# Four-layer graph network: fused mask and maximum, split first load, half-group last step, new engine orders

**Profile.** How to read it: one execution, slowest core, us unless ns; L and a number is a source line. 1 busy time by engine, 2 the same in 40 slices (tenths; PEclk the granted TensorE clock), 3 DMA queues, 4 the chain that set the end, 5 groups by cost and what they waited for, 6 DMA issues and landing times.

```text
span 257.2 us, 5390 instructions; the slowest of 8 cores (253.5 to 257.2 us)
## 1 busy us (share of the span) xinstructions
PE 236.3 (92%) x1661; PEld 157.4 (61%) x1661; DVE 221.5 (86%) x495; ACT 209.1 (81%) x550; POOL 126.5 (49%) x148
## 2 busy tenths in 40 slices
PE   7597869899999999999999999999999999999962
PEld 2593636676758787669987575655564555545531
DVE  1158997999999999999979898999888969899695
ACT  5467999898999999899993979799977778776840
POOL 5434564487986649769944746025305011051130
PEclk9779997999999999999999999999999999999995
DMA  5887000000000000000000000000000000000005
GB/s 141 208 151 190 3 0 0 3 1 0 4 1 3 0 4 0 0 4 0 4 0 1 3 0 3 0 3 1 1 0 3 0 3 0 3 0 1 3 1 163
DMA packets 9917, 5.80 MB, mean 23 GB/s; under 512 B 289, under 2 KB 9761, under 8 KB 9890
## 3 DMA queue, kind: packets, MB, share of 16 engines
q1 hardware_dynamic: 7778, 4.42, 7.5%
q10 hardware_dynamic: 2112, 1.05, 1.3%
HBM read 4.42 MB, written 1.05 MB: 21 GB/s over the span
## 4 chain that ended last, share of the span: by engine, by line
PE 58%; DVE 19%; issue 8%; DMA 4%; SPq 4%; ACT 3%; POOL 2%; DVEq 1%; POOLq 1%; ACTq 0%
PE banks L484 11%; PE banks L486 11%; PE banks L485 11%; PE banks L626 8%; DMA xw<-in_x 4%; DVE negmax L1299 4%; PE banks L615 3%; DVE logit L1288 3%; PE banks L700 3%; PE banks L734 3%; PE banks L721 2%; SPq L453 2%; DVE u_t L1330 2%; PE banks L679 2%; PE banks L668 1%
## 5 line engine op out<-in xcount | busy, mean ns | idle before, releaser
L889 ACT ACTIVATE prob<-prob,negmax 128x128 f32<-128x128 f32 x128 | 49.4, 392 | 0.5 <-DVE negmax L1302 0.4
L1096 POOL TENSOR_TENSOR prob<-prob,rowinv 128x512 f32<-128x512 f32 x31 | 32.3, 1061 | 21.5 <-DVE rowinv L1317 21.5
L626 PE MATMUL banks<-u_t,probT 128*128 128x128 f32 x256 | 32.0, 279 | 0.0
L626 PEld LDWEIGHTS banks<-u_t,probT 128*128 128x128 f32 x256 | 30.5, 195 | 1.3 <-DVE probT L1323 0.6
L889 ACT ACTIVATION_READ_ACCUMULATOR prob<-prob,negmax 128x1 f32 x128 | 24.5, 191 | 0.0
L484 PE MATMUL banks<-agg_hi_t,wih_hi 128*128 128x512 f16 x60 | 22.7, 379 | 0.6 <-DVE agg_lo_t L1410 0.6
L485 PE MATMUL banks<-hs_lo,whh_hi 128*128 128x512 f16 x60 | 22.7, 379 | 0.0
L486 PE MATMUL banks<-hs_hi,whh_lo 128*128 128x512 f16 x60 | 22.7, 379 | 0.0
L484 PE MATMUL banks<-hs_hi,whh_hi 128*128 128x512 f16 x60 | 22.7, 379 | 0.0
L486 PE MATMUL banks<-agg_hi_t,wih_lo 128*128 128x512 f16 x60 | 22.7, 379 | 0.0
L485 PE MATMUL banks<-agg_lo_t,wih_hi 128*128 128x512 f16 x60 | 22.7, 379 | 0.0
(11 more groups left out here) (212 smaller groups left out, 674.8 us busy)
## 6 DMA issues: line engine op xcount, KB each, us to landing
xw<-in_x SPq DMA_DIRECT2D x4, 256.0 KB, 9.4
fc_sb<-in_fc SPq DMA_DIRECT2D x2, 512.0 KB, 8.1
...
```

Source lines behind the costliest of these rows:

```text
L626: last = mm(bank_of(st)[:, 0:D], probT[:, b % RPT, cols(h)], u_t[:, b % RU, cols(h)], start=(h == 0), stop=(h == HEADS - 1))
L889: a.activation(prob[:, b % RP, cols(h)], prob[:, b % RP, cols(h)], ACT.Exp, bias=negmax[:, b % RP, h:h + 1], accum_out=rowsum[:, b % RP, h ...
L1096: p.tensor_tensor(four(prob[:, b % RP, c]), four(prob[:, b % RP, c]), rowinv[:, b % RP, 4 * half:4 * half + 4].unsqueeze(2) .broadcast_to( ...
```

**Old kernel.**

| what | value |
|---|---|
| time, median of 3 runs | 260.21 us |
| time of the profiled execution | 259.31 us |
| its span, slowest core | 257.2 us |
| TensorE (PE) busy | 236.3 us, 92% |
| vector engine (DVE) busy | 221.5 us, 86% |
| scalar engine (ACT) busy | 209.1 us, 81% |
| GpSimd (POOL) busy | 126.5 us, 49% |
| PE busy, 20 to 30 us and 30 to 40 us | 8.59 and 6.39 of 10 us |
| PE busy, 170 to 190 us | 19.99 of 20 us |
| DVE busy, 30 to 40 us | 9.84 of 10 us |
| granted TensorE clock, 10 to 20 us | 0.69 |

**Computes.**

```python
# layer 0, per graph (128 nodes, 128 features, 8 heads)
feat = (h @ fc_w + fc_b)                        # 8 heads of 128
logits = q + k.T                                # 128 x 128 per head
masked = logits + (1 - adj) * -1e9
masked = leaky_relu(masked, 0.01)
out = sigmoid(concat(softmax(masked) @ feat) @ fp_w + fp_b + h)
# layer 3, five times
m = h @ weight[l]; agg = A.T @ m
r, z = sigmoid(i_r + h_r), sigmoid(i_z + h_z)
n = tanh(i_n + r * h_n)
h = (1 - z) * n + z * h
```

**Modification.** The first weight load comes in two halves with a signal each, the row load goes ahead of it, one scalar moves from the broadcast load into the weight pack, and the broadcast load goes behind the third load of x. The mask and the maximum become one instruction per head, eight for a block, that writes the negated masked logits and the minimum of each head; the leaky function and the exponential take the sign back. The last of the 20 recurrent steps becomes two steps of two graphs each, and the output goes in five parts, each placed in the lists after its group has finished. The lists of all four engines are new. Of them the beginnings and ends are shown here.

```diff
+FINISHED = [g for layer, g in GRU_STEPS if layer == LAYERS - 1]
+LAST = len(GRU_STEPS) - 1
+GRU_STEPS.append(GRU_STEPS[LAST])
+def graphs_of(s):
+    return range(GB) if s < LAST else range(GB // 2) if s == LAST else range(GB // 2, GB)
+def part_of(s):
+    return slice(graphs_of(s)[0] * N, (graphs_of(s)[-1] + 1) * N)
+def leaves(k):
+    return FINISHED[min(k, S - 1)], graphs_of(0 if k < S - 1 else LAST + k - S + 1)
...
     "tensor": """
-        PH:0@0 PQ@0 HT:0,0@1 PG:0@2 PG:1@3 PB@4 KQ:0@1 U:0@0,3 U:1@2,0 PS@1 S:0@4,5 S:1@6,7 HT:0,1@3 PO@2 PW:0@0
+        PH:0@0 PB@1 PQ@1 HT:0,0@0 PG:0@2 PG:1@3 KQ:0@1 PS@0 ADJ:0@4 PO@2 HT:0,1@3 S:0@6,7 U:0@2,5 S:1@0,1 PW:0@2
...
-        AG:18@4 GH:18@2 GH:19@5 AG:19@3 GR:18@6 GR:19@4 GI:18@6 GI:19@7 GU:18@4 GU:19@6 XT:0@7 PH:1@5 XT:1@7 XT:2@6
-        XT:3@5
+        GR:15@3 GI:15@0 GR:16@2 GU:15@1 GI:16@0 GH:16@3 T:17@1 XT:0@2 GU:16@5 AG:17@3 GH:17@4 T:18@0 GR:17@1 AG:18@3
+        GU:17@2 GI:17@0 GR:18@3 GH:18@2 GI:18@0 T:19@3 GU:18@1 AG:19@0 AG:20@3 XT:1@2 GH:19@4 GR:19@5 GR:20@3 GH:20@1
+        GI:19@2 GI:20@5 GU:19@3 GU:20@4 XT:2@5 XT:3@4 XT:4@5
...
     "vector": """
-        LN:0,0 AL:0 AE:0 LN:0,1 AL:1 HT:0,0 AM:1 PQ PG:0 PE PG:1 LN:0,2 KQ:0 KB:0,1 U:0,1 S:0 S:1 SM:0 LN:0,3 HT:0,1
+        LN:0,0 LN:0,1 HT:0,0 PQ AE:0 AL:0 PG:0 AE:1 PE KQ:0 PG:1 LN:0,2 PS S:0 HT:0,1 SM:0 S:1 S:2 LN:0,3 SM:1 SM:2
...
-        LO:16 GM:17 GI:17 AG:18 AG:19 GM:18 ZD:17 GM:19 GI:18 GI:19 DF:18 DF:19 ZD:18 ZD:19 XT:0 HW:18 XT:1 XT:2 XT:3
+        LO:15 AG:17 XT:0 HW:16 AG:18 GM:17 GI:17 DF:17 GM:18 GI:18 HW:17 AG:19 AG:20 XT:1 GM:19 GM:20 GI:19 GI:20
+        DF:19 DF:20 ZD:19 ZD:20 XT:2 XT:3 XT:4
...
-                sp.dma_start(fc_sb[:, 0], fc_pack[0].rearrange("h p d -> p h d")).then_inc(fc_loaded.sem, 16)
                 sp.dma_start(row_sb[:, :], row_pack).then_inc(row_loaded.sem, 16)
+                for half in range(2):
+                    sp.dma_start(fc_sb[:, 0, 4 * half:4 * half + 4], fc_pack[0, 4 * half:4 * half + 4].rearrange("h p d -> p h d"))\
+                        .then_inc(fc_loaded[half].sem, 16)
...
-                sp.dma_start(spread_sb[:, :], spread_pack.partition_broadcast(128)).then_inc(spread_loaded.sem, 16)
                 load_x(2)
+                sp.dma_start(b2_sb, spread_pack.partition_broadcast(128)).then_inc(spread_loaded.sem, 16)
...
-                        v.tensor_tensor(logit[:, b % RT, :].rearrange("p (h j) -> p h j", h=HEADS),
-                                        two_banks(st).rearrange("p (h j) -> p h j", h=HEADS),
-                                        l0_mask[:, g % 2, cols(j)].unsqueeze(1).broadcast_to([128, HEADS, N]), ALU.add)\
-                            .then_inc(s_masked.sem, 1)
...
+                        for h in range(HEADS):
+                            last = v.tensor_tensor_reduce(logit[:, b % RT, cols(h)], two_banks(st)[:, cols(h)],
+                                                          l0_mask[:, g % 2, cols(j)], -1.0, 3e38, ALU.add, ALU.min,
+                                                          negmax[:, b % RP, h:h + 1])
+                        last.then_inc(s_masked.sem, 1)
...
-                        v.tensor_reduce(m, t.rearrange("p (h j) -> p h j", h=HEADS), AX.X, ALU.max, negate=True)\
-                            .then_inc(s_max.sem, 1)
-                        dve.wait_ge(*s_max.at(b))
                         v.scalar_tensor_tensor(m, m, 0.01, m, ALU.mult, ALU.min).then_inc(s_negmax.sem, 1)
```

More of the change, by code:

```diff
@@ L32 @@
 AT_MASK = AT_BHH + 3
-WEIGHT_COLS = AT_MASK + B
+AT_EPS = AT_MASK + B
+WEIGHT_COLS = AT_EPS + 1
 RHN = (2, 1, 1, 4)
@@ L45, with last_of @@
 SIGMOID_FROM = 6
+FINISHED = [g for layer, g in GRU_STEPS if layer == LAYERS - 1]
[7 more added lines that the diff above has]
+    return FINISHED[min(k, S - 1)], graphs_of(0 if k < S - 1 else LAST + k - S + 1)
+def last_of(k):
+    return sum(len(leaves(i)[1]) for i in range(k + 1)) - 1
 WARM_UP = (12,3)
@@ L91 @@
[L91 to L100, removed]
@@ new lines @@
+        PW:4@2 PT:4@1,6 PT:5@7,4 O:4@1 S:9@6,7 U:5@5,1 U:6@4,5 O:5@1 HT:1,0@3 U:7@4,0 PT:6@6,5 D1:0@3 HT:0,3@0
+        S:10@6,7 O:6@4 U:8@3,1 V1:0@4 PT:7@5,6 PT:8@7,2 KQ:3@0 PT1:0@7 U:9@6,1 O1:0@7 O:7@4 S:11@6,7 S:12@2,3 PT:9@0,4
+        O:8@5 U:10@6,4 U:11@7,0 Z:0@1 S:13@2,3 PT:10@7,0 O:9@6 U:12@4,7 O:10@0 HT:1,1@6 H:0@1,5 PT:11@2,3 D1:1@6 Y:0@2
+        O:11@6 S:14@2,3 S:15@0,1 U:13@5,6 PT1:1@7 V1:1@5 U:14@4,2 PT:12@5,7 HT3:0@6 U:15@4,2 O1:1@6 HT:1,2@5 AG:0@3
+        O:12@0 PT:13@1,6 GI:0@0 D1:2@5 GH:0@3 GR:0@4 GU:0@1 O:13@5 Z:1@4 V1:2@3 PT1:2@6 PT:14@2,0 H:1@4,1 O1:2@5
@@ new lines @@
+        PT:15@4,1 Y:1@3 O:14@0 O:15@1 T:1@0 GH:1@3 Z:2@1 AG:1@2 HT3:1@0 GR:1@4 GU:1@0 AG:2@4 GI:1@5 HT:1,3@3 H:2@1,5
+        GH:2@4 D1:3@0 V1:3@1 Y:2@4 GR:2@5 T:3@4 PT1:3@1 GI:2@0 O1:3@1 GH:3@0 AG:3@4 GU:2@5 HT3:2@1 GR:3@3 GI:3@4
+        GU:3@5 PH:1@3 Z:3@2 T:4@3 GH:4@5 H:3@2,4 AG:4@3 AG:5@2 Y:3@4 GH:5@5 GR:4@3 T:7@5 GR:5@4 GU:4@2 HT3:3@3 GI:4@4
+        GI:5@5 AG:6@3 GU:5@2 AG:7@5 GR:6@4 GI:6@3 GH:6@5 GH:7@2 GU:6@0 GR:7@4 GI:7@3 T:8@5 GU:7@0 AG:8@4 GH:8@2 GR:8@3
+        T:9@4 T:10@5 GI:8@0 GU:8@3 AG:9@4 AG:10@5 GH:9@2 GR:9@0 GU:9@3 GI:9@0 GR:10@1 GH:10@0 T:11@3 GI:10@1 GH:11@2
@@ L111 @@
[L111 to L115, removed]
@@ new lines @@
+        PW:3 LK:8 E:7 E:8 HT:1,0 U:7,0 LA:0,3 LK:9 PW:4 E:9 HT:0,3 E1:0 PL:2 PT:7,0 PT:7,1 V1:0 U:8,1 PT1:0 KQ:3 LK:10
+        U:9,0 E:10 PT:9,0 LA:2,0 X1:1 LK:11 LK:12 U:11,0 U:11,1 Z:0 E:11 E:12 HT:1,1 H:0 LK:13 E:13 E1:1 U:12,1 U:13,0
+        X1:2 LK:14 V1:1 PT1:1 U:13,1 U:14,0 U:14,1 HT3:0 PT:12,0 N:0 LK:15 PT:12,1 HT:1,2 AG:0 E:14 E:15 LA:2,1 GR:0
+        E1:2 Z:1 GU:0 GN:0 V1:2 PT1:2 H:1 HI:0 PT:14,0 PT:14,1 PT:15,0 PT:15,1 LA:2,2 X1:3 T:1 AG:1 N:1 HT3:1 GH:1
+        GR:1 Z:2 I:1 AG:2 GU:1 HT:1,3 GN:1 H:2 GH:2 V1:3 HI:1 E1:3 GR:2 PT1:3 T:3 AG:3 GN:2 HT3:2 GU:2 GR:3 LA:2,3
@@ new lines @@
+        HI:2 N:2 GU:3 Z:3 GN:3 T:4 H:3 GH:4 AG:4 AG:5 HI:3 GH:5 T:7 GR:4 GR:5 N:3 GU:4 HT3:3 AG:6 GN:4 GN:5 AG:7 GU:5
+        GR:6 HI:4 HI:5 GU:6 GN:6 GR:7 T:8 AG:8 GU:7 GN:7 GR:8 T:9 T:10 GN:8 AG:9 AG:10 GU:8 GR:9 HI:8 GU:9 GN:9 GR:10
+        T:11 AG:11 GN:10 GU:10 GR:11 T:12 T:13 GN:11 AG:12 GU:11 AG:13 GR:12 HI:11 GN:12 GU:12 T:14 GR:13 AG:14 GU:13
+        GN:13 GR:14 T:15 T:16 AG:15 AG:16 GN:14 GU:14 GR:15 GN:15 GU:15 GR:16 T:17 HI:15 GN:16 AG:17 GU:16 T:18 AG:18
+        GR:17 HI:16 GU:17 GN:17 GR:18 T:19 GN:18 AG:19 AG:20 GU:18 GR:19 GR:20 GN:19 GN:20 GU:19 GU:20 XT:0 XT:1 XT:2
@@ L119 @@
+        XT:3 XT:4
     """,
     "gpsimd": """
[L121 to L124, removed]
@@ L125 @@
-        NM:15,0 PL:2 J:0 XL:1 LN:1,3 LN:2,2 XL:2 LN:3,1 LA:3,1 J:1 XL:3 LN:2,3 LN:3,2 DF:1 LN:3,3 J:2 J:3 LO:3 LO:4
-        DF:5 DF:7 HW:7 LO:7 HW:10 LO:11 ZD:13 HW:14 DF:15 DF:17 HW:17 HW:19
+        PC LN:0,0 AM:0 LN:0,1 KB:0,0 KB:0,1 AM:1 PL:0 LN:0,2 XB:0 KB:1,0 NM:0,0 NM:0,1 KB:1,1 NM:1,0 NM:1,1 NM:2,0
+        XB:1 NM:2,1 NM:3,0 NM:3,1 AM:2 LN:0,3 KB:2,0 NM:4,0 KB:2,1 NM:4,1 NM:5,0 NM:5,1 LN:1,0 LA:1,0 NM:6,0 NM:6,1
+        NM:7,0 NM:7,1 NM:8,0 NM:8,1 PL:1 XB:2 NM:9,0 NM:9,1 KB:3,0 KB:3,1 LN:2,0 XL:0 NM:10,1 PL:2 LN:1,1 NM:11,0
@@ L127 @@
+        NM:11,1 NM:12,0 XB:3 NM:12,1 LN:3,0 LA:3,0 LN:1,2 NM:13,0 XL:1 J:0 LN:2,1 NM:14,0 NM:14,1 NM:15,0 LO:0 LN:2,2
+        LN:3,1 LA:3,1 LN:1,3 J:1 XL:2 LO:1 LN:3,2 LA:3,2 LN:2,3 LO:2 XL:3 LO:3 LN:3,3 J:3 LO:4 HW:6 LO:6 ZD:7 HW:7
+        DF:8 LO:7 LO:8 LO:9 HW:10 DF:11 HW:11 LO:11 HW:12 HW:14 HW:15 DF:16 ZD:16 LO:16 ZD:17 DF:18 ZD:18 HW:18 HW:19
+        HW:20
     """,
     "vector": """
-        LN:0,0 AL:0 AE:0 LN:0,1 AL:1 HT:0,0 AM:1 PQ PG:0 PE PG:1 LN:0,2 KQ:0 KB:0,1 U:0,1 S:0 S:1 SM:0 LN:0,3 HT:0,1
@@ new lines @@
+        ADJ:0 KQ:1 E:0 U:1,0 ADJ:1 U:1,1 PW:0 S:3 PW:1 E:1 PT:0,0 PT:0,1 U:2,0 U:2,1 LK:3 E:2 SM:3 PT:1,0 PT:1,1 S:4
+        O:0 S:5 E:3 SM:4 U:3,0 HT:0,2 O:1 U:4,0 U:4,1 S:6 PT:2,1 PT:3,0 SM:5 KQ:2 PT:3,1 E:4 SM:6 O:2 ADJ:2 ADJ:3 S:7
+        O:3 E:5 S:8 PT:4,0 PT:5,0 LK:7 E:6 SM:7 X1:0 O:4 SM:8 LN:1,0 PT:5,1 U:5,0 U:5,1 PW:2 U:6,0 PW:3 S:9 U:6,1 SM:9
+        HT:1,0 U:7,1 E:7 AL:1 PT:6,0 E:8 PT:6,1 D1:0 O:5 O:6 S:10 PW:4 HT:0,3 U:8,0 E:9 PT:8,0 PT:8,1 E1:0 AM:3 SM:10
+        KQ:3 O1:0 LN:2,0 O:7 U:9,1 S:11 E:10 PT:9,1 S:12 SM:11 X1:1 NM:10,0 O:8 U:10,0 U:10,1 SM:12 LN:1,1 PT:10,0
@@ new lines @@
+        PT:10,1 Z:0 O:9 LA:1,1 PR E:11 S:13 HT:1,1 O:10 SM:13 E:12 PT:11,0 PT:11,1 D1:1 Y:0 LN:3,0 O:11 S:14 U:12,0
+        X1:2 LN:1,2 S:15 LA:1,2 N:0 SM:14 SM:15 E1:1 E:13 I:0 O1:1 NM:13,1 AG:0 O:12 HT:1,2 LN:2,1 U:15,0 PT:13,0
+        PT:13,1 AL:2 E:14 D1:2 GH:0 E:15 GM:0 U:15,1 GI:0 Z:1 NM:15,1 O:13 DF:0 ZD:0 E1:2 AL:3 HW:0 O1:2 LN:2,2 Y:1
+        LN:3,1 O:14 O:15 X1:3 LN:1,3 AG:1 N:1 LA:1,3 GM:1 Z:2 GI:1 AG:2 HT:1,3 DF:1 ZD:1 HW:1 D1:3 Y:2 LN:3,2 E1:3
+        GM:2 GI:2 O1:3 LN:2,3 AG:3 GH:3 DF:2 ZD:2 HW:2 GM:3 AE:2 GI:3 Z:3 AE:3 N:2 I:2 DF:3 J:2 ZD:3 HW:3 AG:4 Y:3
@@ new lines @@
+        LN:3,3 AG:5 LA:3,3 GM:4 GM:5 N:3 I:3 GI:4 GI:5 AG:6 DF:4 DF:5 AG:7 ZD:4 ZD:5 HW:4 HW:5 GM:6 GI:6 LO:5 DF:6
```

(68 more changed lines are left out.)

93 lines of the change are left out of this document (36 added, 57 removed).

**After the run.** The kernel now needs 3.4% less time.

The changed kernel takes 251.53 us (median of 4 runs, 251.15 to 251.91), the kernel before 260.31 us (260.03 to 260.43). The ratio is 0.9664, 95% interval 0.9642 to 0.9686: 8.8 us or 3.4% faster. One run of an experiment (291.7 us) and two of the kernel before beside it (290.0 and 290.7) fell into a slower state, with a lower granted clock on one die, and are in no time here.

What follows compares the result with a forecast made beforehand. The chain of waits was taken to run mostly on the vector engine from 24 to about 80 us, with TensorE full from 80 to 240. 260.2 - 2.5 - 3 - 3.4 = 251.3 us, stated as 251.5, range 246.5 to 257.5.

Steps and rivals of the forecast that it cites:

- the second step: Attention blocks, 24 to about 80 us: fused operations save 0.2 to 0.7 us in each of some nine chain blocks, 3 us.
- The start: First attention block: key correction and first product ahead of the third group's statistics, loads reordered; 2.5 us earlier start.
- The end: Group update to last residual addition: 5.2 us becomes 1.8, two groups stored before, half a group left; 3.4 us less.
- the final store's latency stays: After the last residual addition: the final store's latency was claimed unchanged, with no saving counted.
- The other side: Attention blocks: fused operations cost 0.35 us or more each, new orders stall TensorE; 262 us, chance of slower 0.10.

**Why the prediction was right, and where a step of it was wrong.**

The forecast was 251.5 us, in a range of 246.5 to 257.5; 251.53 was measured. It was the sum of three savings: 2.5 us at the start, 3 in the attention blocks from the fused operation, 3.4 at the end. The sum held, but its terms measured 3.3, 2.3 and 2.5 us, with 0.7 not placed, so that it came out within 0.1 us is luck; and the second step failed.

**The main cause.** The 8.8 us come from three places. On the latest core the first logit product starts 3.3 us earlier (21.6 us as the mean of four runs with the new start, 24.9 of three with the old one); from it to the last gate product the kernel takes 220.5 instead of 222.8 us, 2.3 less; and from there to the end 2.5 less. That is 8.1 us; the other 0.7 was not placed. The middle part is there only while the fused operation and the new orders stand together. The orders with mask and maximum apart took 265.0 us, the fused operation in the old orders 267.6 us, each slower than the 260.3 of the kernel before, and both together 251.5.

**The start** was forecast by the in-order lists: the key correction stood behind statistics that waited for a load. In the new list it runs at 18.04, right after its input, where it had run at 22.02 us, 2.4 after its input. Over the four kernels with the new start and the three with the old one, the first product was 2.2 us earlier in the median core, 3.3 in the latest; 2.5 was near. With the old loads and the old order there put back the kernel took 256.0 us, the latest core began 4.5 us later, and the middle stayed 220.5: a TensorE that is full afterwards only passes a lead on, as forecast. But the list is only part of it. On two of the eight cores of the kernel before the correction had followed its input at once, and on the latest core with the old start put back it ran 0.03 us after its input, which was itself 4.3 us late: 2.1 by the arrival of the first weights, 1.7 by the bias products in TensorE's list, which the forecast had named, and 0.5 by the lower clock. The first products of the first weights started at 7.9 us in the median core with the new loads and at 9.4 with the old ones. What the loads and the orders are worth apart was not run.

**The fused operation** was the step that failed: 0.2 to 0.7 us saved in each of "some nine blocks" that "lie on the chain" was written as a term of its own. Its price was right: eight operations took 1.77 us against 2.42, 0.65 less. But a saved time on an engine becomes time of the kernel only if what stands behind it can move up. In the old lists it could not. With the fused operation alone the kernel was 7.3 us slower, 5.5 of them in the middle. It writes the maximum at the moment of masking, so it must wait for the buffer earlier than the old mask did; one such wait of 2.71 us held TensorE for 3.83. With five buffers instead of three the kernel took 261.9 us, and the vector engine idled 3 of 20 us between 40 and 60. The new lists fill it to 19.87 of 20 us. There every tenth counts: with the two longer operations back, and the maximum where the fused one has it ready, the middle took 235.4 us instead of 220.5. So the 2.3 us measured in the middle lie near the 3 forecast, but they are the gain of the pair; that the number came near is luck.

The clock is part of it. Before, on the two cores whose granted clock stayed full from 20 us on, the middle took 221.7 and 221.9 us; on the five where it fell between 30 and 50 us (to 0.83 to 0.90 over 10 us), in or behind a stretch in which TensorE was busy only 6.4 to 7.7 of 10 us, 222.7 to 223.5. (The eighth core's clock fell ahead of its first logit product, and its middle took 221.7.) The busy share alone does not tell why it fell: the two cores that kept the full clock were busy 7.1 of 10 us in the same stretch. After the change no core's clock fell between 20 and 80 us. By an estimate from these cores about 1.0 of the 2.3 us is thus clock (222.8 less 221.7 or 221.9), and no term of the forecast had it. The Trainium skill says of TensorE ("TensorE: Matmul & The Clock Gate", Part 1) that the clock has two levels, 1.2 and 2.4 GHz, and that activity lifts the throttle. The trace agrees on the levels: with the fused operation alone, after 3.83 us of standing, products of 512 columns came 0.43 us apart, otherwise 0.21 to 0.22.

That the one wait of 2.71 us reached three engines is the in-order lists again. The Trainium skill says so in "PSUM — Partial Sum Buffer", Engine vs sequencer instructions: the queues of ScalarE, VectorE and GpSimd are strictly first in, first out. Here GpSimd stood 4.41 us behind the same wait.

**The end** was forecast at 3.4 us: the 5.2 us from the last update of a group to the last residual addition would become 1.8, with two groups stored before and half a group left. They became 2.7 us (242.73 to 245.42), 2.5 less. What missed is what is left there: two groups' additions are done early, and those of a whole group and of both halves, eight of 128 columns, still stand at the end and take 2.49 us. None of the groups is stored before, either: the scalar engine's list has all five stores behind its last gates, so the first was issued only at 241.71 of 249.4 us. Another 0.8 us, which the forecast did not count, came ahead of the update, which now starts 1.3 instead of 2.1 us after the last gate product. So from the last gate product to the last addition 7.3 us became 4.0, 3.3 less.

That the final store's latency stays was wrong as well: it took 3.2 us to the end instead of 2.4, which leaves 2.5 of the 3.3. On all eight cores a load of 8 KB of instructions, the program's own code, started 1.7 to 2.7 us before the end. About when it started the store's transfers stopped, with 0.5 to 5 KB to go, for 0.5 to 1.5 us, and they went on within 0.01 us of its end. With mask and maximum apart, and the ends of the lists the same, no such load fell there, and the last store took 1.9 us: an estimated 1.3 us of the 3.2 are this load.

**The other side**, fused operations of 0.35 us, did not come: they started every 0.21 us. Its 262 us is not its own sum, either: 0.4 us in each of sixteen blocks is 6.4, and 260.2 + 6.4 - 3.4 is 263.2.
